# Two-layer token mixer with experts: on GpSimd, the sends of the last two attention turns are issued ahead of the output scatters of two early groups of expert tiles

**Profiler page.** The page is one execution under the profiler, slowest core; times in us unless marked ns, Lnnn a source line. Parts: engine busy times, 40 slices in busy tenths (PEclk is TensorE's granted clock), DMA queues, the critical chain, the costliest instruction groups (busy, mean ns, idle before and its releaser), DMA issues.

```text
span 1087.2 us, 21329 instructions
## 1 busy us (share of the span) xinstructions
PE 783.9 (72%) x6215; PEld 586.7 (54%) x6215; DVE 736.1 (68%) x2701; ACT 285.6 (26%) x501; POOL 556.8 (51%) x771
## 2 busy tenths in 40 slices
PE   2798400008868899992238989999999999887681
PEld 2787400006657788882114556566556666565571
DVE  4278668395556688884127778898888998844441
ACT  0455474402212122330001322222222222221120
POOL 5002645786878222223886556666666421125674
PEclk9998555558889899997566889999999999878896
DMA  9992022314883333333110001111111001025770
GB/s 219 322 308 62 2 40 57 87 46 111 216 208 88 76 80 80 80 75 102 50 36 23 20 28 45 44 39 41 42 36 41 22 23 31 23 59 132 194 151 27
DMA packets 157908, 91.50 MB, mean 84 GB/s; under 512 B 86363, under 2 KB 148687, under 8 KB 157304
## 3 DMA queue, kind: packets, MB, share of 16 engines
q1 hardware_dynamic: 135768, 61.10, 22.3%
q0 software_dynamic: 11088, 23.34, 7.9%
q10 hardware_dynamic: 10960, 5.91, 2.3%
HBM read 34.09 MB, written 38.64 MB: 67 GB/s over the span
## 4 chain that ended last, share of the span: by engine, by line
PE 22%; DVE 13%; issue 6%; POOL 4%; DMA 3%; SPq 2%; ACTq 1%; ACT 1%; DVEq 0%; POOLq 0%
PE psum L2193 5%; PE psum L2212 3%; DMA a_xT<-a_row 2%; POOL a_got L1958 2%; SPq L1909 2%; PE psum L2287 1%; PE psum L2298 1%; PE psum L2288 1%; DVE a_xf L2584 1%; DVE a_pz L2517 1%; PE psum L2242 1%; PE psum L2345 1%; DVE a_xn L2490 1%; DVE a_c L2548 1%; DVE a_wl L2554 1%
## 5 line engine op out<-in xcount | busy, mean ns | idle before, releaser
L1361 POOL DMA_INDIRECT rows_in<-h,e_place x96 | 103.5, 1078 | 28.9 <-issue 27.4
L2193 PE MATMUL psum<-a_qkv,cst 96*96 96x512 f32 x224 | 114.4, 618 | 1.7 <-DVE a_qkv L2499 1.6
L1958 POOL DMA_INDIRECT a_got<-rows_out,h_tok x96 | 96.5, 1005 | 36.8 <-issue 16.5
L1444 ACT ACTIVATE e_hh<-psum 128x1024 f16<-128x1024 f32 x62 | 63.5, 1024 | 193.0 <-PE psum L1499 183.9
L1982 POOL DMA_INDIRECT rows<-a_row,a_place x48 | 47.9, 998 | 124.3 <-DVE a_place L2621 108.5
L1686 DVE SCALAR_TENSOR_TENSOR e_hl<-psum,e_hh 128x1024 f16<-128x1024 f32 x62 | 75.8, 1223 | 45.3 <-ACT e_hh L1444 45.3
L1513 PE MATMUL psum<-m_w2h,e_hh 128*128 x496 | 91.9, 221 | 0.0
L1514 PE MATMUL psum<-m_w2l,e_hh 128*128 x496 | 91.9, 221 | 0.0
L1515 PE MATMUL psum<-m_w2h,e_hl 128*128 x496 | 91.8, 221 | 0.0
L1991 POOL DMA_INDIRECT out_dram<-a_x_og,a_x_r x62 | 60.6, 977 | 38.6 <-DVE a_x_og L2688 22.5
L2212 PE MATMUL psum<-a_wqkv,a_xnT 128*96 128x512 f32 x128 | 74.4, 712 | 7.0 <-DVE a_qkv L2499 5.7
(11 more groups left out here) (416 smaller groups left out, 2416.8 us busy)
## 6 DMA issues: line engine op xcount, KB each, us to landing
rows_in<-nothing SPq DMA_DIRECT2D x1, 7936.0 KB, 35.1
rows_out<-e_og SPq DMA_DIRECT2D x62, 128.0 KB
a_x_r<-rows ACTq DMA_DIRECT2D x31, 132.0 KB, 2.8
m_w<-in_x_dram SPq DMA_DIRECT2D x2, 1728.0 KB, 9.6
m_w<-in_x_dram SPq DMA_DIRECT2D x2, 1632.0 KB, 8.3
h_tok<-h_rows SPq DMA_DIRECT2D x1, 3168.0 KB, 15.4
h_rows<-h_tok SPq DMA_DIRECT2D x1, 2112.0 KB, 9.4
h_tok<-in_txt_dram SPq DMA_DIRECT2D x1, 2048.0 KB, 16.0
```

The source lines that it names most:

```text
L1361: V.indirect_dma_start(rows_in, bass.IndirectOffsetOnAxis(ap=place[:, k, j:j + 1], axis=0), row16[:, j].rearrange("p h d -> p (h d)"), Non ...
L1444: A(hh[i % 3][:].rearrange("p c n -> p (c n)"), psum[:, 1024 + 1024 * (i % 2):2048 + 1024 * (i % 2)], ACT.Relu).then_inc(s_hh, 1)
L1958: nc.gpsimd.indirect_dma_start(got[j % NR][:, k], None, g["rows_out"], bass.IndirectOffsetOnAxis(ap=h_tok[:, j, D + k:D + k + 1].bitcast(I ...
L2193: pe.matmul(bank[b][0:L2, :], con(m), flat(x), start=True, stop=True).then_inc(s, 1)
```

**Old kernel.**

| stretch of the span, us | PE busy | DVE busy | ACT busy | POOL busy | granted PE clock | DMA share |
|---|---|---|---|---|---|---|
| 985 to 1012 | 17.66 | 13.01 | 5.30 | 20.38 | 0.94 | 0.61 |
| 1012 to 1034 | 14.54 | 9.08 | 3.47 | 12.04 | 0.77 | 0.76 |
| 1034 to 1066 | 26.65 | 14.74 | 7.88 | 24.38 | 1.00 | 0.69 |
| 1066 to 1087 | 1.11 | 0.42 | 0.00 | 8.56 | 0.61 | 0.04 |

**Reference program.**

```python
def _L1_ffn_ref(x, W1, b1, W2, b2, Wg, bg):
    xf = x.reshape(Bs * Ns, Ds)                 # 6144 tokens of 128 numbers
    idx = jnp.argmax(xf @ Wg + bg, axis=-1)     # one of 8 experts for each token
    out = jnp.zeros_like(xf)
    for e in range(8):
        y = jax.nn.relu(xf @ W1[e] + b1[e]) @ W2[e] + b2[e]
        out = jnp.where((idx == e)[:, None], y, out)
    return out
# h = h + attention(layernorm(h));  h = h + experts(layernorm(h))
```

**Modification.** On GpSimd alone, `send(AG - 2)` (turn 14) moves ahead of the scatter of tile 2, and `send(AG - 1)` (turn 15) ahead of the scatters of tiles 3 to 7. No instruction is added or removed, and the order on the other engines is the same.

```diff
                 steps(X[1])
                 steps(X[2])
                 deviation1(AG - 1)
+                send(AG - 2)
                 steps(X[3])
-                send(AG - 2)
+                send(AG - 1)
                 steps(X[4])
-                send(AG - 1)
                 steps.all()
                 steps.all()
```

**Estimate beforehand.** GpSimd was taken as the limit: tile 14 +5.7 us there after the holes' 6.6 us, the same delay by ScalarE's path, perhaps a microsecond back from DMA; sum +5.5 us, 1095 us, range 1090 to 1100.5.

**Outcome.** The kernel now needs 0.63% more time.

The changed kernel takes 1095.01 us (median of 20 runs, 1088.83 to 1107.39) against 1090.3 us for the kernel before beside it (median of 20 runs): ratio 1.0063, 95% interval 1.0043 to 1.0083. One run of the changed kernel (1107.39 us, with a granted clock of 0.827 against 0.831 to 0.853 in the others) counts as slow and is left out of the ratio, which also isn't the plain quotient of the two medians (1.0043). The profiled execution took 1093.49 us, its span 1091.7 us against 1087.2 us.

A forecast was written before the change was run, and what follows sets the result against it.

The forecast's parts named there:

- two holes: GpSimd's pauses of 3.67 us before 1021.04 and 2.94 us before 1033.89, forecast to take up 6.6 us of the delay.
- GpSimd bounds the end: From 1033.89 us GpSimd runs 34 scatters without a pause, 43.4 us; the span ends about 10 us after the last.
- The send is not much earlier: On GpSimd, turn 15's places are ready at 1007.35 us and its send began at 1008.60: about 1 us to gain.
- The scatters owed: After turn 15's send, 22 GpSimd scatters of tiles 3 to 13 take 28.1 us, putting tile 14 5.7 us later.
- The second path: ScalarE's fetch for tile 11 waits for tile 3's landed scatter; fills start near 1018 us instead of 1011.83.
- the second batch: GpSimd's 34 scatters from tile 14 on, starting at 1033.89 us before the change; ScalarE's wait was to delay them 6 us.
- the forecast's way up: Both delays add, or TensorE's clock, 0.77 in the gap before, falls in a longer gap: 1101 us.
- Emptier DMA queues: Less DMA traffic from 995 to 1008 us may bring the places of turn 15 forward by a microsecond.
- The strongest way to the other side: Free DMA queues speed early tiles' fetches and turn 15, so its places come 6 us sooner; end at about 1088 us.

**Why the prediction was right.**

The kernel took 1095.01 us against 1090.3, ratio 1.0063 (1.0043 to 1.0083), where 1095 us and a slowdown within 1% had been forecast. The main cause lies on GpSimd. Its send of turn 15 writes that turn's rows to the places in the table that VectorE has computed for them; moved forward, it waits for these places ahead of ready scatters. So GpSimd lost the 12.46 us in which it used to issue the ten scatters of tiles 3 to 7, and had to issue them behind the send. That is 12.8 us of work, and only two holes, which could hold 6.0 us of it, stood there to take it up; with the send 0.9 us earlier, +5.8 us is left, in the trace. That the median met the forecast to 0.01 us is luck: the kernel before beside it took 1090.3 us and not 1089.64, so the medians lie 4.7 us apart where +5.5 was forecast.

- **GpSimd bounds the end.** Forecast: from tile 14 on its scatters run without a pause, so that the end follows tile 14's arrival there. Right: from tile 14's first scatter to the last it took 42.14 us before and 42.12 after, and then 11.17 and 11.19 us to the end of the span.

- **The send is not much earlier.** The send of turn 15 was forecast to gain 1 us, since its places were there only 1.2 us before it. Counted from VectorE's last instruction for the places of turn 14, it starts at 23.25 us instead of 24.14. The forecast start, 1007.7 us or 23.24 counted so, was met by two misses that cancel: it had the send begin 0.35 us behind the end of the places, and it takes 0.80 us where GpSimd waits for them, while the places themselves came 0.44 us sooner. A wait that stands in GpSimd's stream stops all that is behind it, and here VectorE's program has the results of tiles 3 to 7 ahead of those places, so the five results became ready one by one, the last at 1003.14 us, and GpSimd stood still until 1006.41. The Trainium skill (DMA: Bandwidth & Descriptors, Anatomy of one DMA) says that DMA engines do not wait on semaphores, the issuing sequencer does before dispatch; the idle 12.46 us ahead of the send agree.

- **The scatters owed are the cost.** Forecast: 22 scatters after the send put tile 14 5.7 us later. Measured: 5.80 us (55.23 against 49.43), with GpSimd without a hole all the way. With 12 instead of 8 buffers in the changed kernel, tile 14's result came 3.8 us sooner and its scatter only 0.3 us. With the send behind tile 3, so that two scatters fewer waited, the way from the send to tile 14 fell by 2.52 us. With the send behind tile 5 and four scatters waiting, a hole of 1.75 us stood before tile 14 again, and the last scatter was where it is without the change (91.44 against 91.57 us). So the cost is what is owed less what the holes can hold. A hole's length (3.67 and 2.94 us, 6.6 together, as the prediction added them) includes the 0.30 us that pass between any two indirect DMAs, so the two hold 6.0 us. Ten scatters of 1.276 us less 6.0, less the 0.89 us of the earlier send, give 5.9 us (5.80 measured); eight, with a send 0.14 us later than before, give 4.3 (4.31 measured at tile 14); four, 5.1 us, fit. With the send of turn 15 alone moved, send to last scatter took 74.13 us against 74.10 with both moved and 67.43 before: the move of turn 14's send adds nothing to this stretch.

- **The second path was mis-sized.** ScalarE fetches the rest of tile 11 into the buffer of tile 3 and so waits until tile 3's scatter has landed; its padding fills, and with them the tiles from 14 on, come behind that. The prediction had this wait delay the second batch by 6 us as well, with the fills near 1018 us. They began at 1015.11, 4.6 us later counted from the places of turn 14, and tile 14's result came 2.9 us later. Two terms were off. The 3.0 us from issue to landing had been put behind the end of tile 3's second scatter, but they count from its start, and here 2.4 us passed: that scatter began at 1011.52 and ScalarE's next issue at 1013.92. And the four fills took 3.81 us where 5.34 had been taken over unchanged. In the traces of the six kernels they took 5.15 to 5.34 us where they began up to 27.95 us from the places of turn 14, and 3.81 to 4.06 where they began from 28.76 on; why isn't known. Tile 14's result was 2.9 us early for its scatter, so this path set nothing, and the two delays overlapped instead of adding, which had been the forecast's way up. The Trainium skill (Perfetto Trace Analysis, DMA Instruction — SWDGE (GPSIMD)) says that the profiler's end of such an instruction is the end of descriptor generation, not of the transfer; that agrees, as the record ended at 1012.49 and ScalarE's wait 1.4 us later.

- **Emptier DMA queues gave nothing that can be shown.** They had been forecast to bring the places of turn 15 forward by perhaps a microsecond. They came 0.44 us sooner in the changed kernel and 0.52 us later with the send of turn 15 alone moved, with the same empty stretch in both.

- **The strongest way to the other side** was that the freed queues bring the places 6 us sooner. That didn't happen, by the same numbers. TensorE's granted clock between 1012 and 1034 us did fall, from 0.77 to 0.61. Both are means over its two levels: in the kernel before it was 1.00 (2.4 GHz) up to 1019 us and 0.50 (1.2 GHz) from 1020 to 1028, in the changed kernel 0.50 from 1014 to 1030. It fell both times in a stretch in which TensorE started no matmul, 1016 to 1020 us in the kernel before and 1012 to 1016 in the changed one. It cost nothing that shows: with 12 buffers the mean was 0.77 again and the last scatter came only 0.3 us sooner.

Single runs of each of these kernels spread over 0.9 to 1.7% (the kernel before from 1081.37 to 1097.09 us in 35 runs), so the timed ratios of the experiments alone settle none of this except that the send behind tile 5 doesn't cost 2 us; the distances within the traces, one for each kernel, do. With the send of turn 15 alone moved, the median was 3.5 us below that with both moved (1091.5 against 1095.01 us), with overlapping intervals of the ratios. Why the places of turn 15 vary between 22.0 and 23.3 us after those of turn 14 stays open. They came earliest (22.00 and 22.28) in the two traces in which turn 14's send was moved too, so a small gain from that move isn't excluded.

**What to carry to other kernels.**

Before an instruction is moved forward in the stream of an engine that bounds the end, compare when its input is ready with when the engine gets to it: here that was 1.2 us, of which 0.8 pass even when the engine stands waiting, and the work that it overtook was 12.8 us long. What is overtaken isn't lost if the engine has holes later, so sum the holes up to the last one that matters, without the gap that stands between any two instructions (6.0 us here): four scatters fit into them, eight and ten did not. And the chain of waits names one path; a result that is ready 3.7 us before its consumer begins, where 0.8 us is usual, shows that another one binds.

**What the runs showed of the hardware.**

The rate at which GpSimd issues indirect DMAs of 128 rows did not change with what else the DMA engines did. From tile 14's first scatter to the last, 33 steps took 42.12 to 42.14 us in all six kernels, 1.28 us each (0.97 busy and 0.30 between), though the mean DMA share from 1034 to 1066 us ranged from 0.65 to 0.80.
